# Transposed scores of two attentions computed in four column tiles of the TensorE array

**Profile.** The page is one execution under the profiler, slowest core; times in us unless marked ns, Lnnn a source line. Parts: engine busy times, 40 slices in busy tenths (PEclk is TensorE's granted clock), DMA queues, the critical chain, the costliest instruction groups (busy, mean ns, idle before and its releaser), DMA issues. The chain is left out here.

```text
span 3391.1 us, 54257 instructions
## 1 busy us (share of the span) xinstructions
PE 3119.8 (92%) x19282; PEld 1272.1 (38%) x19282; DVE 2544.2 (75%) x4696; ACT 2311.7 (68%) x4177; POOL 336.6 (10%) x1109
## 2 busy tenths in 40 slices
PE   9669999999999999998898389999999999999988
PEld 6412222222222222222676144444444444445343
DVE  7688888888888888982676385959586767768445
ACT  3237777787777777777454167776767677777755
POOL 0220000000000000000664200000000000000000
PEclk9869999999999999999999599999999999999999
DMA  5520101010101000000133798989888989898321
GB/s 188 167 80 10 41 11 41 10 41 10 40 12 29 23 23 29 10 1 1 38 119 127 239 297 283 308 265 309 270 288 273 289 268 298 273 302 281 109 77 38
DMA packets 340301, 468.02 MB, mean 138 GB/s; under 512 B 28256, under 2 KB 314944, under 8 KB 337472
## 3 DMA queue, kind: packets, MB, share of 16 engines
q1 hardware_dynamic: 337408, 462.70, 42.1%
q10 hardware_dynamic: 576, 1.57, 0.2%
q0 software_dynamic: 2048, 0.27, 0.1%
HBM read 249.18 MB, written 214.70 MB: 137 GB/s over the span
## 5 line engine op out<-in xcount | busy, mean ns | idle before, releaser
L571 DVE TENSOR_REDUCE b_MX<-b_pS 128x2 f32<-128x1024 f32 x1024 | 1207.7, 1221 | 179.1 <-PE b_pS L462 174.7
L554 ACT ACTIVATE b_PT<-b_pST 128x512 f32<-128x512 f32 x2048 | 1058.7, 602 | 284.7 <-PE b_pST L490 284.7
L490 PE MATMUL b_pST<-b_QS,b_KS 98*128 98x512 bf16 (+1 forms) x2048 | 623.1, 386 | 6.9 <-ACT b_PT L554 6.8
L502 PE MATMUL b_pO<-b_PT,b_V 128*32 128x512 f32 x4096 | 546.5, 606 | 0.1
L1018 DVE TENSOR_REDUCE f_MX<-f_pS 128x1 f32<-128x512 f32 (+3 forms) x896 | 472.2, 584 | 94.3 <-PE f_pS L888 91.7
L981 ACT ACTIVATE f_PT<-f_pST 128x768 f32<-128x768 f32 (+3 forms) x480 | 339.9, 717 | 249.9 <-PE f_pST L926 246.8
L984 ACT ACTIVATE f_PT<-f_pST 128x1024 f32<-128x1024 f32 (+2 forms) x448 | 370.7, 865 | 76.8 <-PE f_pST L914 75.2
L490 PEld LDWEIGHTS b_pST<-b_QS,b_KS 98*128 98x128 bf16 (+1 forms) x2048 | 157.3, 97 | 639.1 <-ACT b_PT L554 517.9
L462 PE MATMUL b_pS<-b_KS,b_QS 64*128 64x512 bf16 x2048 | 336.6, 395 | 44.3 <-DMA b_QS<-QKS 20.7
L1024 DVE CUSTOM_DVE_ANT_0 f_BD<-f_pS,f_BD 128x384 f32<-128x384 f32 (+2 forms) x512 | 255.3, 529 | 154.2 <-PE f_pS L894 126.8
L939 PE MATMUL f_pO<-f_PT,f_V 128*32 128x512 f32 (+3 forms) x2560 | 302.8, 545 | 0.0
(11 more groups left out here) (185 smaller groups left out, 2880.4 us busy)
## 6 DMA issues: line engine op xcount, KB each, us to landing
f_BD<-RS SPq DMA_DIRECT2D x128, 768.0 KB, 5.4
PS<-f_BD SPq DMA_DIRECT2D x112, 768.0 KB, 7.0
RS<-f_RB SPq DMA_DIRECT2D x128, 512.0 KB, 6.6
f_REL<-PS SPq DMA_DIRECT2D x128, 512.0 KB, 8.6
QKS<-a_PARTS SPq DMA_DIRECT2D x32, 384.0 KB, 4.4
b_QS<-QKS SPq DMA_DIRECT2D x384, 32.0 KB, 2.1
QKS<-m_PARTS SPq DMA_DIRECT2D x32, 384.0 KB, 4.4
f_QS<-QKS SPq DMA_DIRECT2D x192, 64.0 KB, 5.5
```

The source lines that it names most:

```text
L490: nc.tensor.matmul(bank[:, :], KS[u // UNITS % 2][rows, h, j * P:(j + 1) * P], QS[u % 4][rows, h, :], start=True, stop=True).then_inc(st_r ...
L502: ins = nc.tensor.matmul(pO[DP * h:DP * (h + 1), :], V[pair % 2][:, j, DP * h:DP * (h + 1)], PT[s % PTS][:, h, :], start=(j == 0), stop=(j ...
L554: nc.scalar.activation(PT[s % PTS][:, h, :], pST[n % ST_BANKS][:, :], ACT.Exp).then_inc(st_taken, 1)
L571: nc.vector.tensor_reduce(part, pS[n % S_TILES][:, :, :], AX_X, ALU.max).then_inc(item_taken, 1)
```

**Timings so far.**

- time, median of 3: 3386.82 us (3384.55 to 3390.82)
- the profiled execution: its time / its span in the trace: 3392.91 us / 3391.1 us
- TensorE (PE) busy: 3119.8 us, 92%
- weight load (PEld) busy: 1272.1 us, 38%
- VectorE (DVE) busy: 2544.2 us, 75%
- ScalarE (ACT) busy: 2311.7 us, 68%
- first attention, L490: first and last score matmul start: 209.4 and 1597.2 us

**Computes.**

```python
attn = softmax(einsum('bhnd,bhmd->bhnm', q, k) * scale)             # first, full
out = einsum('bhnm,bhmd->bhnd', attn, v)

att = einsum('bhtd,bhsd->bhts', q, k) * scale + einsum('bhtd,tsd->bhts', q, embk[rel])
att = softmax(where(causal, att, -inf))                             # second, causal
y = einsum('bhts,bhsd->bhtd', att, v) + einsum('bhts,tsd->bhtd', att, embv[rel])
```

**Patch.** In the first attention the score of a head is no longer one matmul with a 128-column stationary operand but four, each with 32 keys as its stationary operand, in the column tile at 0, 32, 64 or 96 and with the same 512 moving columns; they write the four 32-partition parts of the same PSUM bank. In the second attention the same is done to the scores and to the items of the kinds "r", "s" and "b", but only in steps with `f0 == 0`; in other steps, and in the lead before the first step, they stay on the whole array.

```diff
@@ full_attention_stage, score(s, h)
-                nc.tensor.matmul(bank[:, :], KS[u // UNITS % 2][rows, h, j * P:(j + 1) * P], QS[u % 4][rows, h, :],
-                                 start=True, stop=True).then_inc(st_ready, 1)
+                for k in range(0, P, DP):
+                    ins = nc.tensor.matmul(bank[k:k + DP, :], KS[u // UNITS % 2][rows, h, j * P + k:j * P + k + DP], QS[u % 4][rows, h, :],
+                                           start=True, stop=True, tile_position=(0, k), skip_group_check=True)
+                ins.then_inc(st_ready, 1)
@@ relative_attention_stage
+            def product(out, stationary, moving, columns):
+                if not columns:
+                    return nc.tensor.matmul(out, stationary, moving, start=True, stop=True)
+                for k in range(0, P, DP):
+                    ins = nc.tensor.matmul(out[k:k + DP, :], stationary[:, k:k + DP], moving, start=True, stop=True, tile_position=(0, k), skip_group_check=True)
+                return ins
+
-            def do_item(item):
+            def do_item(item, columns=False):
...
-                        ins = nc.tensor.matmul(bank[:, e * MAXPOS:(e + 1) * MAXPOS], q_of(2 * k + e), ES[:, :], start=True, stop=True)
+                        ins = product(bank[:, e * MAXPOS:(e + 1) * MAXPOS], q_of(2 * k + e), ES[:, :], columns)
...
-                    ins = nc.tensor.matmul(bank[:, 0:hi - lo], q_of(h), KS[pair % 2][0:SROWS, h, lo:hi], start=True, stop=True)
+                    ins = product(bank[:, 0:hi - lo], q_of(h), KS[pair % 2][0:SROWS, h, lo:hi], columns)
...
-                    ins = nc.tensor.matmul(bank[:, 0:nb * P], q_of(k), KS[pair % 2][0:SROWS, k, lo:lo + nb * P], start=True, stop=True)
+                    ins = product(bank[:, 0:nb * P], q_of(k), KS[pair % 2][0:SROWS, k, lo:lo + nb * P], columns)
...
-                        ins = nc.tensor.matmul(out[:, f0 * P:BLK], KS[pair % 2][:, h, j * P:(j + 1) * P], QS[u % 4][:, h, f0 * P:BLK], start=True, stop=True)
+                        ins = product(out[:, f0 * P:BLK], KS[pair % 2][:, h, j * P:(j + 1) * P], QS[u % 4][:, h, f0 * P:BLK], f0 == 0)
...
-                        do_item(item)
+                        do_item(item, columns=steps[s][4] == 0)
```

**Effect.** Change in run time: -1.8%.

| | before | after |
|---|---|---|
| time, median | 3385.69 us (3383.91 to 3390.82, 4 runs) | 3326.53 us (3320.95 to 3330.86, 4 runs) |
| ratio | | 0.9822, 95% interval 0.9803 to 0.984 |
| profiled span | 3391.1 us | 3325.5 us |
| value products of the first attention, first to last start | 214.9 to 1599.1: 1384.2 us | 211.3 to 1543.3: 1332.0 us |
| value products of the second attention, first to last start | 1939.1 to 3219.7: 1280.6 us | 1889.1 to 3152.0: 1262.9 us |

The kernel is 59 us faster, 1.8%. Of the 65.6 us between the two profiled spans, 52.2 lie in the first attention and 17.7 in the second; the stretch between the attentions, which the change doesn't touch, came out 5.8 us longer (340.0 and 345.8 us).

What follows compares the result with a forecast made beforehand. TensorE was taken to set the pace in the first attention, busy 1097.41 of 1100 us. Gains of 87 us there and 20 us in the second attention gave 3387 - 87 - 20 = 3280 us, range 3220 to 3350.

Steps and rivals of the forecast that it cites:

- Two of the four changes of layout in a step disappear: First attention, TensorE's step of 2.61 us: two array layout changes of some 0.12 us go, about 0.24 us a step, 123 us.
- The four pieces of a score stream side by side: First attention scores: four loads and four matmuls should stream together, the four loads fitting in a score's 0.21 us.
- strongest way to the other side: First attention: score pieces not fully side by side cost 0.10 us more each, about 3470 us; chance of slower 0.14.
- VectorE leaves at most 0.28 us a step: First attention: VectorE, busy 0.89 of the time, and two score buffers return some gain as waits; 0.17 us a step, 87 us.
- 35 us at most in the second attention, of which 20 count: Second attention, 144 steps without band tiles: two 0.12 us changes go, 35 us at most; narrow products lose some, 20 us counted.

**Why the prediction was right, and which term was too large.**

The kernel went from 3385.69 to 3326.53 us, 59 us faster; 3280 us had been forecast, with a range of 3220 to 3350. The direction and the mechanism were right; the gain was little over half of the 107 us forecast, because the part that comes back as waits had been put at 0.07 us a step and was about 0.13.

**The main cause.** In the first attention the scores and the value products now share one layout of the array, which takes 0.23 us off TensorE's own step (the scores of 128 keys for 512 queries and four heads, two items, and the value products of the step before), from 2.61 to 2.38 us. The two buffers through which TensorE hands the items, untransposed scores, to VectorE give about half of that back, and of some 104 us that the first attention could have gained, 52 arrive. The proof is a pair of runs in which VectorE had only half of the row maximum to take, so that it held no buffer long: with the column tiles 3247.08 us, without them 3360.96, 114 us apart instead of 59, and 104 of them between the first and the last value product of the first attention (1273.7 and 1377.6 us).

**Two of the four changes of layout in a step disappear, 0.12 us each, 0.24 us a step: held.** The changed kernel's step is 2.38 us against 2.61 where VectorE doesn't hinder it. The trace shows both halves of it: the first value matmul starts 0.23 us after the last score's, where it took 0.32 us, and the next scores start 0.86 us after the first value matmul (802.70 to 803.56), where it took 1.00 us (802.65 to 803.65). The count, 123 us over 512 steps, was somewhat high: 104 us came, since steps with whole-array transposes save less and one early wait became 4 us longer. The Trainium skill (TensorEngine Tiling (Array Packing), Key Properties) says that a change of the tiling mode drains the engine, while a change of tile in one mode doesn't. This trace agrees: the weight load that sat idle for 0.84 us ahead of a whole-array score now takes place while the value products still stream. It had not been waiting for ScalarE, which had emptied the buffer that this score goes to a microsecond earlier.

**The four pieces of a score stream side by side: held.** Three scores take 0.75 us in twelve matmuls as they took 0.76 us in three, and four loads take 0.10 us. The forecast's strongest way to the other side, 0.10 us more for each score, didn't happen.

**VectorE leaves at most 0.28 us a step, some of the gain returns as waits, so 0.17 of the 0.24 us count, 87 us: the term that was too large.** It came out at 52 us, 0.10 us a step. The forecast named the wait but didn't work it out; its bound was read from VectorE's busy share, as if VectorE could become fully busy. Here it can't, without holding up TensorE, because the two buffers are filled one right after the other. After the change VectorE can begin on the first buffer 0.44 us after TensorE starts its load (801.93 to 802.37). Unhindered, TensorE comes to the second buffer 0.2 us after the first (four loads of 0.1 us spread over 0.31 us), and fills it 0.04 us after VectorE has let go of it (two of the four reductions that take 4.74 us from 802.37 on end at 804.74, the load starts at 804.78). So VectorE is kept busy if TensorE starts on the first buffer at least 0.44 us before VectorE is through with its two reductions, and TensorE is kept busy if it starts at most 0.2 - 0.04 = 0.16 us before. Both can't be: 0.28 us go to one or the other. A step in which TensorE comes late takes TensorE's 2.38 us and makes VectorE idle, which makes TensorE early the next time; that step ends by VectorE's 2.36 + 0.28 = 2.64 us. They take turns, as the trace has it (2.38, 2.63, 2.38), and the mean is about 2.51 us. Before, TensorE's 2.61 us was already almost the 2.64 us of the other side, so little was lost there (halving VectorE's work shortened the stretch of the value products by 7 us); from that point on, by this working, each 0.1 us taken from TensorE's step is worth 0.05. A run that took the row maximum over 480 of 512 columns, on top of the change, bears the rule out: VectorE's work fell by 0.13 us a step, the step by 0.07 us to 2.435, and the kernel took 3292.25 us, where 3294 had been worked out ahead from this rule and 3263 for the case that VectorE's throughput alone sets the step.

**35 us at most in the second attention, of which 20 count: probably too large as well, and less well measured.** With the column tiles kept in the first attention alone the kernel took 3332.75 us, ratio 0.9848 (0.9834 to 0.9863) against 0.9822 (0.9803 to 0.984) for the whole change, which leaves 6 to 9 us for the second, and the two intervals overlap. The spans of its value products are 1262.9, 1263.4 and 1256.6 us in three traces with the change and 1280.6, 1266.5 and 1270.6 in three without, 12 us apart in the mean and spread by up to 14 among themselves. That the column tiles help there is likely but not shown; where the rest of the 35 us went, and whether narrow products cost something there, stays open.

**What to carry to other kernels.**

On TensorE, look for changes of layout in the weight loads: a load that sits idle until the products ahead run out, though its inputs are there, marks one (0.84 us of idle loading here). Its price is smaller than that idle time: 0.09 and 0.14 us at the two that went here, by the starts of the matmuls on either side. Work next to column-tiled products could be put into their layout without a cost that the trace shows (three scores 0.75 us instead of 0.76). Before counting the whole of such a gain, look at the engine that takes the products: with two buffers filled back to back and that engine's work within about 0.3 us of the step, only half of the gain on the first engine came through in this kernel, and the sign of it was steps that alternate between two lengths.

**What the runs showed that was not expected.**

- Weights of the next column-tiled product are loaded while the tiles still stream the one before: eight loads of value weights spread over 0.34 us from the start of the last score on, four of the next score in 0.11 us during the value products. These products use the same rows of the array. The Trainium skill (TensorE: Matmul & The Clock Gate, Part 3: Packing small matmuls — row/col tiling) lists weight loads as overlapping with running matmuls only when the row group differs, though it also names the background weight buffer; here the loads overlap within one row group.
- The trace of the changed kernel has 28756 matmul records instead of 19282, and TensorE's busy time still fell, from 3119.8 to 3024.1 us.
- A VectorE freed of half of its work in the first attention, about 0.53 us in each of 1024 reductions, brought the kernel before 23 us and the changed one 79. In the traces the first value product came 20 and 17 us earlier, because VectorE also sets the pace of the items ahead of the first step; between the first and the last value product of the first attention it brought 7 us before the change and 58 after. The same work of VectorE was nearly free there before the change and dear after it.
